# Reordered evacuations, a shorter last chunk and paired weight rounding in a fused attention and FFN kernel

### What is the reference?

```python
# X is [2, 1024, 512], W_in [1536, 512], W_out [512, 512]; gate, up [512, 1536], down [1536, 512]
xn = layernorm(x)
Q, K, V = split(xn @ W_in.T + b_in)
Q, K = rope(Q), rope(K)                      # first 256 features
A = sum_over_tokens(K / |K| * V)             # one row per batch
s = (A * Q) @ W_out.T + b_out + xn
fuse = silu(xn @ fp8(gate_w) * gate_scale) * (xn @ fp8(up_w) * up_scale)
g = silu(fuse @ fp8(down_w) * down_scale)
out = x + s * g
```

### What does the change do?

ACT's order in the tile loop is altered: the transpose bank of tile t+2 is emptied ahead of xn of tile t+3 and of the square of the keys. DVE squares three of the four blocks of the key weights, ACT one. The matmul that adds the A sums over partitions, and the one for f1, come one step of i later. The gram of tile 8 is moved from step 11 to step 12. All fp8 blocks go in pairs on ACT and DVE, with altered schedules. In the last chunk POOL multiplies xn + bias by g and adds x ahead of time, so that DVE has two operations for a tile and not three, and the last tile's output product, its two DVE operations and its store are cut into two halves of 256 columns.

```diff
-ROUND_K = [0] * 2 + [1] * 8 + [0] * 6
+ROUND_K = [0, 0, 2, 0, 2, 0, 2, 0, 2] + [0] * 7
-ROUND_GU = [2, 2, 2, 2, 0, 2, 2, 0, 2, 0, 0, 2]
+ROUND_GU = [2, 2, 2, 2, 2, 2, 0, 2, 0, 2, 0, 0]
-UP_K = [0] + [1] * 8 + [0] * 6 + [1]
-UP_POST = [2, 2, 1, 1]
-UP_GU = [2, 2, 1, 1, 2, 1, 1, 1, 0, 1, 0, 1]
-UP_Q = [1] * KC
+UP_K = [0, 2, 0, 2, 0, 2, 0, 2] + [0] * 7 + [2]
+UP_POST = [2, 0, 2, 0]
+UP_GU = [2, 2, 2, 2, 2, 0, 2, 0, 2, 0, 0, 0]
+UP_Q = [2, 0, 2, 0]
...
 # gpsimd
+            def gated_residual(t):
+                pool.wait_ge(xb_ready, t + 1)
+                pool.wait_ge(g_ready, t + 1)
+                n = done(pool.tensor_tensor(xb[:, t % TPC, :], xb[:, t % TPC, :], gg[:, t % TPC, :], ALU.mult))
+                pool.wait_ge(pool_done, n)
+                pool.tensor_tensor(xb[:, t % TPC, :], xb[:, t % TPC, :], xf[:, t % TPC, :], ALU.add)\
+                    .then_inc(xbg_ready, 1)
...
 # scalar
-            sum_squares("k", 2)
+            weight_high("k", 0, 1)
             evacuate_turned(0)
-            weight_high("k")
+            weight_high("k", 1, KC)
...
             for t in range(NT):
+                if t + 2 < NT:
+                    evacuate_turned(t + 2)
                 if t + LAG < NT:
                     xn_high(t + LAG)
                     normalise(t + LAG)
                 square_k(t)
-                if t + 2 < NT:
-                    evacuate_turned(t + 2)
...
 # scale_up: one Square and one Abs for each pair [k:k + 2], not for each block
...
 # vector
+            def take_last_out():
+                j, y = NCH - 1, SC["y0"] + (NCH - 1) // 2
+                for t in range(j * TPC, NT):
+                    b = PLACE_B[("out", j, t % TPC)]
+                    dve.wait_ge(g_ready, t + 1)
+                    dve.wait_ge(out_stored[t % 3], 16 * (t // 3))
+                    parts = [half_of(h) for h in range(2)] if t == NT - 1 else [slice(0, D)]
+                    for h, cols in enumerate(parts):
+                        bank = ring_a[0] if h else ring_b[b % NB]
+                        dve.wait_ge(b_full, b + h + 1)
+                        dve.scalar_tensor_tensor(yy[:, t % 3, cols], bank[:, cols], inv[:, y:y + 1],
+                                                 gg[:, t % TPC, cols], ALU.mult, ALU.mult).then_inc(y_ready, 1)
+                        dve.wait_ge(y_ready, t + h + 1)
+                        dve.wait_ge(xbg_ready, t - j * TPC + 1)
+                        dve.tensor_tensor(yy[:, t % 3, cols], yy[:, t % 3, cols], xb[:, t % TPC, cols], ALU.add)\
+                            .then_inc(out_ready, 1)
...
             statistics(0)
-            k_square(1)
-            xn_low(0)
-            squared = k_square(3)
+            for k in range(1, KC):
+                squared = k_square(k)
             dve.wait_ge(dve_done, squared)
             add_squares("k")
+            xn_low(0)
...
 # tensor
-                    if j == 0 and i == 1:
+                    if j == 0 and i == 2:
                         sum_partitions("a")
-                    if j == 0 and i == 2:
+                    if j == 0 and i == 3:
                         sum_partitions("f1")
...
+            sum_partitions("k")
             transposes(0)
-            sum_partitions("k")
             for t in range(NT):
                 k_tile(t)
                 if t + 2 < NT:
                     transposes(t + 2)
-                if t >= LAG:
+                if t >= LAG and t != TPB + LAG:
+                    if t == TPB + LAG + 1:
+                        gram(TPB)
                     gram(t - LAG)
```

More of the change, by code:

```diff
@@ L252, in build @@
         xb_ready = sem("xb_ready")
+        xbg_ready = sem("xbg_ready")
         y_ready = sem("y_ready")
@@ L286, in squares_place, with half_of @@
             return split_of(kind)[0]
+        def half_of(h):
+            return slice(h * D // 2, (h + 1) * D // 2)
         def raw_of(key):
@@ L350, in store @@
             def store(t):
+                if t == NT - 1:
+                    for h in range(2):
+                        sp.wait_ge(out_ready, t + h + 1)
+                        cols = half_of(h)
+                        sp.dma_start(out[t * P:(t + 1) * P, cols], yy[:, t % 3, cols]).then_inc(out_stored[t % 3], 16)
+                    return
                 sp.wait_ge(out_ready, t + 1)
@@ L392, in _ @@
             for n in range(3):
-                sp.wait_ge(out_stored[n], 16 * len(range(n, NT, 3)))
+                sp.wait_ge(out_stored[n], 16 * (len(range(n, NT, 3)) + (n == (NT - 1) % 3)))
         @block.gpsimd
@@ L508, in _ @@
                         finish(t)
+                else:
+                    for t in range(j * TPC, (j + 1) * TPC):
+                        gated_residual(t)
         @block.scalar
@@ L538, in scale_up @@
             def scale_up(blocks):
-                for n in blocks:
-                    key, k = QUANT[n // KC], n % KC
+                for n in blocks[::2]:
+                    key, k, end = QUANT[n // KC], n % KC, n + 2
                     wait_raw(act, key, k)
                     if key[0] in "gu":
[L544 to L549, removed]
+                        nc.scalar.activation(squares_place(key)[:, k:k + 2, :], raw_of(key)[:, k:k + 2, :], ACT.Square,
+                                             accum_out=ssq[:, col_of(key), k:k + 1]).then_inc(squares_ready, 2)
+                    if end > NMAGIC:
+                        act.wait_ge(rounded, end - NMAGIC)
+                    nc.scalar.activation(magic[:, n % NMAGIC:n % NMAGIC + 2, :], raw_of(key)[:, k:k + 2, :], ACT.Abs,
+                                         scale=MAGIC_UP).then_inc(scaled_up, 2)
             def weight_high(kind, k0=0, k1=KC):
@@ L554, in weight_high @@
                 act.wait_ge(scale_ready, SPLIT.index(kind) + 1)
-                act.wait_ge(split_squares_ready, {"k": 2, "q": 6, "o": 10}[kind])
+                act.wait_ge(split_squares_ready, {"k": 1, "q": 5, "o": 9}[kind])
                 for k in range(k0, k1):
@@ L727, in add_squares @@
             def add_squares(name):
-                cols = sum_cols(name)
+                cols, parts = sum_cols(name), slice(0, KC)
                 if name[0] == "f":
+                    parts = slice(0, KC, 2)
                     dve.wait_ge(squares_ready, 2 * KC * (int(name[1]) + 1))
                 else:
-                    dve.wait_ge(split_squares_ready, {"k": 2, "q": 6, "o": 10}[name])
-                dve.tensor_reduce(ssqp[:, cols], ssq[:, cols, :], AX_X, ALU.add).then_inc(ssqp_ready, 1)
+                    dve.wait_ge(split_squares_ready, {"k": 1, "q": 5, "o": 9}[name])
+                dve.tensor_reduce(ssqp[:, cols], ssq[:, cols, parts], AX_X, ALU.add).then_inc(ssqp_ready, 1)
             def take_sums(dst, name, mul, add):
@@ L801, in ffn_scale, with quantised @@
                     .then_inc(ffn_scale_ready, 1)
-            def quantised(key, k, width):
+            def quantised(key, k):
                 kind, n = key
                 if kind == "d":
-                    return wd[:, n * KC + k:n * KC + k + width, :]
-                return (wg if kind == "g" else wu)[:, k:k + width, n * D:(n + 1) * D]
+                    return wd[:, n * KC + k:n * KC + k + 2, :]
+                return (wg if kind == "g" else wu)[:, k:k + 2, n * D:(n + 1) * D]
             def quantise(blocks):
[L811 to L816, removed]
+                for n in blocks[::2]:
+                    key, k, end = QUANT[n // KC], n % KC, n + 2
+                    big = magic[:, n % NMAGIC:n % NMAGIC + 2, :]
                     wait_raw(dve, key, k)
@@ L820, in quantise @@
                         dve.wait_ge(rounded, n)
-                    then(dve.scalar_tensor_tensor(added, big, MAGIC_MIN, raw_of(key)[:, k:k + width, :], ALU.max,
+                    then(dve.scalar_tensor_tensor(msum[:, :, :], big, MAGIC_MIN, raw_of(key)[:, k:k + 2, :], ALU.max,
                                                   ALU.add))
@@ L824, in quantise @@
                         dve.wait_ge(squares_ready, end)
-                    dve.scalar_tensor_tensor(quantised(key, k, width), big, MAGIC_MIN, added, ALU.max, ALU.subtract)\
-                        .then_inc(rounded, width)
-                    n = end
+                    dve.scalar_tensor_tensor(quantised(key, k), big, MAGIC_MIN, msum[:, :, :], ALU.max, ALU.subtract)\
+                        .then_inc(rounded, 2)
             def take_k(t):
@@ L974, in take_out @@
                         .then_inc(yg_ready, 1)
-                    if j == NCH - 1:
-                        dve.wait_ge(yg_ready, t + 1)
-                        dve.tensor_tensor(yy[:, t % 3, :], yy[:, t % 3, :], xf[:, t % TPC, :], ALU.add)\
+            def take_last_out():
[13 more added lines that the diff above has]
+                        dve.tensor_tensor(yy[:, t % 3, cols], yy[:, t % 3, cols], xb[:, t % TPC, cols], ALU.add)\
                             .then_inc(out_ready, 1)
             statistics(0)
```

(22 more changed lines are left out.)

### What does the profiler show before the change?

The page is one execution under the profiler, slowest core; times in us unless marked ns, Lnnn a source line. Parts: engine busy times, 40 slices in busy tenths (PEclk is TensorE's granted clock), DMA queues, the critical chain, the costliest instruction groups (busy, mean ns, idle before and its releaser), DMA issues.

```text
span 460.4 us, 5764 instructions
## 1 busy us (share of the span) xinstructions
PE 430.1 (93%) x2070; PEld 198.7 (43%) x2078; DVE 247.7 (54%) x396; ACT 220.6 (48%) x402; POOL 176.1 (38%) x216
## 2 busy tenths in 40 slices
PE   1889898799998999899999999999999999999995
PEld 1334354344453444344444444444444444444442
DVE  4779988855849996855345201434540134364126
ACT  5998887643686747761344341023534101353310
POOL 2698899766633436615100090210007212000400
PEclk9999999899999999999999999999999999999999
DMA  8771425002122222023200000230000004000002
GB/s 276 248 275 49 138 65 210 0 3 91 14 79 91 92 93 93 0 91 108 76 1 0 1 0 0 70 114 2 0 0 1 0 29 154 1 0 0 1 0 92
DMA packets 15435, 29.47 MB, mean 64 GB/s; under 512 B 1712, under 2 KB 1712, under 8 KB 15408
## 3 DMA queue, kind: packets, MB, share of 16 engines
q1 hardware_dynamic: 15408, 29.12, 19.3%
HBM read 24.92 MB, written 4.19 MB: 63 GB/s over the span
## 4 chain that ended last, share of the span: by engine, by line
PE 62%; ACT 2%; DVE 1%; issue 1%; DVEq 0%; ACTq 0%
PE ring_b L1111 24%; PE ring_a L1111 21%; PE ring_b L1183 9%; PE ring_b L1182 8%; ACT yy L548 1%; ACT wd L564 1%; ACT wo_hi L535 1%; DVE wd L825 0%; DVE msum L821 0%; DVE yy L969 0%; DVE yy L973 0%; DVE yy L977 0%; PE sums L1095 0%; DVE wu L825 0%; DVE ssqp L734 0%
## 5 line engine op out<-in xcount | busy, mean ns | idle before, releaser
L611 ACT ACTIVATE work<-ring_a,ngs 128x512 f32<-128x512 f32 x48 | 33.0, 687 | 109.5 <-PE ring_a L1111 109.3
L1183 PE MATMUL ring_b<-wd,fu 128*128 128x512 bf16 x192 | 72.8, 379 | 0.4
L1111 PE MATMUL ring_b<-xt_hi,wu 128*128 128x512 f16 x192 | 72.8, 379 | 0.0
L1111 PE MATMUL ring_b<-xt_lo,wu 128*128 128x512 f16 x192 | 72.8, 379 | 0.0
L1111 PE MATMUL ring_a<-xt_lo,wg 128*128 128x512 f16 x192 | 72.8, 379 | 0.0
L1111 PE MATMUL ring_a<-xt_hi,wg 128*128 128x512 f16 x192 | 72.7, 379 | 0.0
L1182 PE MATMUL ring_b<-wd,fu 128*128 128x512 bf16 x184 | 69.7, 379 | 1.5 <-ACT wd L564 1.5
L923 DVE TENSOR_TENSOR fu<-work,fu 128x512 f16<-128x512 f32 x36 | 24.9, 692 | 63.8 <-ACT fu L617 63.8
L958 DVE TENSOR_TENSOR raw<-ring_b,ds_row 128x512 f32<-128x512 f32 x16 | 10.9, 690 | 70.4 <-PE ring_b L1183 70.4
L1111 PE MATMUL ring_b<-fu 128*128 128x512 f16 x192 | 45.7, 389 | 2.7 <-DVE ring_b L860 2.7
L917 DVE SCALAR_TENSOR_TENSOR work<-ring_b,nus,work 128x512 f32<-128x512 f32 x48 | 35.7, 745 | 14.8 <-PE ring_b L1111 14.8
(11 more groups left out here) (131 smaller groups left out, 783.4 us busy)
## 6 DMA issues: line engine op xcount, KB each, us to landing
x_in<-x SPq DMA_DIRECT2D x16, 256.0 KB, 2.8
raw<-x SPq DMA_DIRECT2D x16, 256.0 KB, 2.8
out<-yy SPq DMA_DIRECT2D x16, 256.0 KB, 2.0
raw<-gate_w SPq DMA_DIRECT2D x3, 1024.0 KB, 5.7
raw<-up_w SPq DMA_DIRECT2D x3, 1024.0 KB, 5.7
raw<-down_w SPq DMA_DIRECT2D x3, 1024.0 KB, 5.4
raw<-w_qk_t SPq DMA_DIRECT2D x4, 256.0 KB, 4.6
raw<-w_qk_t SPq DMA_DIRECT2D x1, 1024.0 KB, 7.2
```

Source lines behind the costliest of these rows:

```text
L611: nc.scalar.activation(silu_g[:, n % 2, :], ring_a[a % NA][:, :], ACT.Silu, scale=ngs[:, i:i + 1])\
L1111: last = pe.matmul(dst, lhs, rhs, start=start and n == 0, stop=stop and n == len(terms) - 1)
L1183: last = pe.matmul(dst[:, :], fu_lo[:, i, c:c + P], wd[:, i, :], start=False, stop=(i == IB - 1))
```

### How fast was the old version?

| what | value |
|---|---|
| median of three runs | 462.43 us |
| profiled execution: time, span in the trace | 462.19 us, 460.4 us |
| busy: PE, DVE, ACT, POOL | 430.1, 247.7, 220.6, 176.1 us |
| PE busy, 0 to 10 us and 10 to 20 us | 1.27 and 6.64 us |
| PE busy, 120 to 440 us | 316.26 of 320 us |
| ACT, one scaling of x to xn (of two for each tile) | 0.81 us |
| ACT, square of a tile of keys with its sum | 0.61 and 0.19 us |
| DVE, rounding step on one block, on two blocks, 40 to 50 us and over the run | 0.94, 1.27 us |
| end of the last DVE operation, end of the span | 457.6 us, 460.4 us |
| granted TensorE clock, mean | 0.995 |

### What did the forecast say?

TensorE was taken to bound the kernel, busy 430.1 of 460.4 us, so only waits, start and end could be won. Terms 1.4 + 1.4 + 0.5 + 1.0 = 4.3 us took 462.4 to 458.1 us, between 455.0 and 461.2.

### Faster or slower?

New time over old: 1.0194, so slower.

The changed kernel took 471.4 us (median, 470.48 to 471.7), the kernel before 462.38 us beside it: a ratio of 1.0194, with an interval of 1.0177 to 1.021. The profiled execution has a span of 469.1 us against 460.4. The change made the kernel 9.0 us slower.

The account below looks back on a forecast made before the run.

Parts of the forecast that it names:

- The end, 1.4 us from two half operations instead of three whole ones: After the last product: DVE's three operations become two on half the width, needing about 0.8 us; 1.4 us won.
- The A sum one step later takes its wait of 1.4 us away: Gate and up: the f1 sum's wait until DVE has taken the A sum goes one step later; 1.4 us won.
- The wait of 1.5 us for the scaled down weights shortens by 0.5 us: Wait ending behind ACT's and DVE's last blocks: pairs on ACT shorten it a little, 0.5 us won.
- The tile stage wins 1.0 us: Tile stage: of 7.2 us waits for the emptied transpose bank and 2.7 us for gram banks, 1.0 us net won.
- The doubt in the prediction: First tiles: ACT waits for transposes, scales xn twice (1.6 us), then squares keys; POOL's step of 6.16 us isn't shortened.
- its first rotation: First tiles: POOL was to start about 2 us later, because ACT squares the keys only after scaling xn twice.
- Paired rounding frees DVE: Tile stage: DVE rounds two blocks in 1.27 us against 0.94 for one; part of the 1.0 us won.
- The late gram takes most of 2.7 us away: Tile stage: moving the gram later removes most of the 2.7 us wait for gram banks; part of the 1.0 us.
- The strongest way to the other side, 464.1 us by a loss of 5 us in the tile stage: First tiles paced by chain bank, xn, low half, next transpose: 5 us lost against 3.3 won elsewhere; slower overall 0.08.

Follow-up runs that it names:

- the four harmful parts put back: Changed kernel with gate-stage rounding counts, one weight block per tile, ACT's tile-loop order and tile 8's gram in step 11 put back: 461.36 us against 463.1.

### Why was the prediction wrong?

It forecast 458.1 us, 4.3 faster; the kernel took 471.4 us, 9.0 slower. The main cause is one extra pair of weight blocks that DVE rounds in step i = 4 of the first gate stage. DVE adds the squares for the f2 scale (that of the last third of the gate and up weights) only behind it, in its own order, and PE stands 5.64 us before the small matmul that sums them over the partitions (0.47 us before the change). The clock then falls to its 1.2 GHz level for 5 us, which costs another 2.55 us. With only DVE's rounding counts of that stage put back, PE waited 2.40 us there, the clock stayed, and the kernel took 465.9 us against 462.8 for the kernel before beside it: 3.2 us of the 9.0 were left. The other loss is in the tile stage, which took 120.1 us in place of 115.0; the shorter end and the shorter wait for the scaled weights give 2.55 us back.

The steps that failed are these: the altered rounding counts of the gate stage had no term at all, the wait for the A root was counted as won, and the tile stage was counted as 1.0 us won.

- *The end, 1.4 us from two half operations instead of three whole ones.* Right for DVE, and too small in all. From PE's last product to DVE's last result it went from 2.2 to 1.0 us, and the store behind it, for which there was no term, was 0.6 us shorter: 1.85 us in all. With the four harmful parts put back, the kernel with this end took 461.4 us against 463.1.
- *The A sum one step later takes its wait of 1.4 us away.* This step failed, and its failure is where the main loss was overlooked. PE no longer waits for the A root, but it then comes earlier to the f2 sum, and DVE is behind. With this part alone in the kernel before, the A wait went and the f2 wait grew from 0.47 to 2.41 us; the kernel took 464.5 us against 462.8, no gain. The prediction took a wait for a cost by itself and didn't ask which engine was full: in the kernel before, DVE was busy 18.52 of the 20 us from 140 to 160 us. It also passed over the altered counts of the rounding, which add 3.2 us to this full engine ahead of the next sum. Of the 5.2 us by which the f2 wait grew, 1.9 us come with the later A sum and 3.2 us with the pair.
- *The wait of 1.5 us for the scaled down weights shortens by 0.5 us.* Right in kind: it shortened by 0.7 us, to 0.8 us.
- *The tile stage wins 1.0 us.* Wrong in sign; it lost 5.2 us (115.0 to 120.1). The doubt in the prediction was right in part: ACT's new order did make PE wait for xn's low half in the first tiles, 0.93 us at each of two. It also named POOL, without a pause at 6.16 us for a tile, as what sets the step. That was misread: 6.16 us holds for four tiles, the steps behind them were 6.0 to 6.7 us, and POOL paused 0.91 us at 54.93 us. With the change POOL took 7.0 to 7.8 us for a tile with two blocks and 5.5 to 5.7 us for one without, and stood 1.37 us behind DVE in two tiles. Yet its mean step from tile 2 to tile 9 was 6.4 us in both kernels, its first rotation came 2.3 us later, about as forecast, and the stretch from the transpose of tile 5 to that of tile 13 took 51.0 and 51.1 us. So the stage lost its time before tile 5 (3.35 us) and behind tile 13 (1.7 us). Whether POOL sets the pace between them no run tested. The pairs of weight blocks in every other tile, tried alone in the kernel before, turned the wait of 1.84 us at tile 5 into 3.28 with the clock down behind it: 464.8 us against 462.5, though 4 of 10 executions took the time of the kernel before. "Paired rounding frees DVE" counted the 1 us saved in a pair and not that two blocks come at once; and its 1.27 us for two blocks was a mean over steps on one and on two. Steps on two alone took 1.44 us on average in the kernel before, and each pair has a second step, of 1.2 us or of 2.0 and more.
- *The late gram takes most of 2.7 us away.* Wrong. It took the wait for the gram banks away, and PE then arrived early at the transpose of tile 14, whose low half DVE hadn't made: 4.35 us. With the rounding counts of the gate stage and the gram both put back, the two tiles around it were 1.3 us shorter than with the counts alone, and the kernel took 463.9 us where it had been 465.9.
- *The strongest way to the other side, 464.1 us by a loss of 5 us in the tile stage.* The size of that loss was right, 5.2 us, but partly by luck: it was to come from the first tiles alone, and these lost 3.35 us. It missed the gate stage, and so the time.

The parts of the tile stage don't add. ACT's order put back alone left the changed kernel at 471.5 us: the first tiles were 1.6 us shorter, and the tiles behind tile 13 1.1 us longer. How much of the 3.35 us in the first tiles belongs to the order and how much to the pairs stays open; PE's waits there were 5.0 us with both, 4.1 with the order alone (one block for each tile), 3.5 with the pairs alone, and 2.5 with neither. Of the 3.35 us, 0.65 had come by the transpose of tile 2, where the products stayed 0.43 us apart for longer; such a difference comes without the change too, as with the late sums alone in the kernel before the same stretch took 0.87 us more. ACT's order alone and the late gram alone were never put into the kernel before.

Part of the backlog at the f2 sum is that two of DVE's steps before it took 2.00 us and not 1.22; both began while POOL was in a long operation of its own. The section on the hardware has the counts.

### What carries over to other kernels?

A wait in the row of the bottleneck engine is only worth its length if the engine it waits for gets there sooner; look at that engine's busy time up to the next point where the two meet, and add what the change gives it. Moving work earlier in an instruction order delays everything behind it in the same order, so trace what small result stands behind it. Work in lumps of two with the same mean can cost where one lump is longer than the slack of its step.

### What did the runs show of the hardware?

A wait can cost twice, once by its length and once by the clock behind it. Behind a wait of 1.84 us at tile 5 the matmuls went on at 0.22 us in the kernel before; behind 2.51 us in the changed kernel the next twelve took 4.44 us instead of 2.75:

```profile
32.68 0.62 PE L1114 MATMUL turn<-ident,fu 128*128 128x128 f16 x8 [2.51 <-DVE fu L738]
33.14 4.44 PE L1146 MATMUL ring_b<-fu 128*128 128x512 f16 x12
```

The kernel before paid this once as well: behind its wait of 2.68 us for the gram banks twelve matmuls took 4.44 us. It isn't decided by the length alone. With DVE's rounding counts of the gate stage put back, the clock stayed behind a wait of 2.40 us at the f2 sum; with the gram of tile 8 put back as well, it fell in the profiled execution behind the same 2.40 us (the sum's matmul took 0.59 us in place of 0.38). With only the late sums in the kernel before, it fell behind 2.15 us at tile 5. The executions of the kernel with counts and gram put back ran from 462.1 us at a granted clock of 1.000 to 467.9 us at 0.985; those of the kernel before beside it stayed within 461.7 and 464.8 us. The Trainium skill, "TensorE: Matmul & The Clock Gate", section "What's actually happening", has only two levels of the clock, half and full; the traces agree, with matmuls 0.43 or 0.22 us apart.

DVE's second rounding step on two blocks (128x1024) has two durations, and POOL's timeline tells them apart. Over the ten traces 69 of these steps took 1.98 to 2.20 us, and each of the 69 began while POOL was in an operation on 128x512; the other 95 took 1.22 to 1.30 us, and none of them did. A POOL operation that began behind the step's start didn't lengthen it, and took longer itself: at 141.10 us in the changed kernel the step took 1.23 us, and POOL's operation of 141.35 us took 1.99 us. The step of the extra pair, at 158.86 us, began inside a POOL operation, which took its 1.34 us:

```profile
158.45 1.34 POOL L504 TENSOR_TENSOR fu<-work,fu 128x512 f16<-128x512 f32 x1 [4.42 <-ACT fu L639]
158.86 2.00 DVE L845 SCALAR_TENSOR_TENSOR wu<-yy,msum 128x1024 f16<-128x1024 bf16 x1
```

The traces show only that the two go together; no run moved POOL's operation, so it isn't shown to be the cause.
